# Attention's MLP norm: centring moved into the weights, moments by 32-column tiles of TensorE, roots spread by DMA

**Trace summary.** The page is one execution under the profiler, slowest core; times in us unless marked ns, Lnnn a source line. Parts: engine busy times, 40 slices in busy tenths (PEclk is TensorE's granted clock), DMA queues, the critical chain, the costliest instruction groups (busy, mean ns, idle before and its releaser), DMA issues.

```text
span 1551.1 us, 23691 instructions
## 1 busy us (share of the span) xinstructions
PE 1347.4 (87%) x8128; PEld 732.7 (47%) x8128; DVE 1207.2 (78%) x1755; ACT 1025.0 (66%) x1732; POOL 916.1 (59%) x476
## 2 busy tenths in 40 slices
PE   6786888687589889989988889999999999999987
PEld 2245677232133333333333455555555655555553
DVE  2895444378899999999995788888888888888862
ACT  4463344588545655555553788888889888888863
POOL 0357234002699999999982566555665565566540
PEclk9786899899899999999998999999999999999999
DMA  3401211101344334345531211111202121211100
GB/s 106 126 14 35 62 54 40 58 24 36 90 109 106 98 101 115 101 127 155 170 93 23 49 42 35 26 44 28 48 16 49 29 49 29 48 42 35 35 22 28
DMA packets 68188, 96.89 MB, mean 62 GB/s; under 512 B 13754, under 2 KB 28516, under 8 KB 67812
## 3 DMA queue, kind: packets, MB, share of 16 engines
q1 hardware_dynamic: 64612, 90.11, 21.9%
q0 software_dynamic: 2304, 4.74, 0.9%
q10 hardware_dynamic: 1152, 0.53, 0.1%
HBM read 63.86 MB, written 8.41 MB: 47 GB/s over the span
## 4 chain that ended last, share of the span: by engine, by line
PE 43%; DVE 16%; ACT 11%; issue 6%; POOL 2%; DMA 0%; DVEq 0%; ACTq 0%; SPq 0%; POOLq 0%
DVE ssm_state L1658 8%; PE at_two L1979 7%; PE glu_bank L1915 5%; DVE ssm_seen L1667 5%; PE at_one L2075 5%; ACT home_dt L2184 4%; PE glu_bank L1896 4%; PE ssm_bank L1340 4%; PE at_two L1957 4%; PE at_two L2009 3%; PE at_one L1987 3%; PE glu_bank L1941 2%; PE ssm_bank L1374 2%; POOL ssm_dbu L1559 2%; PE ssm_bank L1383 1%
## 5 line engine op out<-in xcount | busy, mean ns | idle before, releaser
L2194 POOL TENSOR_TENSOR at_direct<-at_direct,home_u 128x1024 f32<-128x1024 f32 x64 | 151.1, 2361 | 276.0 <-DVE home_u L2285 276.0
L1559 POOL TENSOR_TENSOR ssm_dbu<-ssm_dtu,ssm_b_all 128x1024 f32<-128x1024 f32 x128 | 298.5, 2363 | 23.8 <-DMA ssm_b_all<-ssm_b_rows 20.4
L1488 ACT ACTIVATE ssm_bank<-home_dt,ssm_decay 128x512 f32<-128x512 f32 x256 | 175.0, 691 | 155.9 <-DVE ssm_state L1658 154.2
L1340 PE MATMUL ssm_bank<-ssm_seen,ident 128*128 128x512 f32 x512 | 250.5, 614 | 30.3 <-DVE ssm_seen L1667 21.6
L1340 PEld LDWEIGHTS ssm_bank<-ssm_seen,ident 128*128 128x128 f32 x512 | 96.1, 194 | 152.8 <-issue 93.0
L1658 DVE TENSOR_TENSOR_SCAN ssm_state<-ssm_bank,ssm_carry,ssm_dbu 128x512 f32<-128x512 f32 x128 | 155.5, 1270 | 0.7 <-POOL ssm_dbu L1559 0.7
L1658 DVE TENSOR_TENSOR_SCAN ssm_state<-ssm_bank,ssm_dbu 128x512 f32<-128x512 f32 x128 | 147.6, 1206 | 4.1 <-POOL ssm_dbu L1559 2.9
L1979 PE MATMUL at_two<-home_u,at_hs 128*128 128x512 f32 x256 | 126.5, 617 | 7.6 <-ACT at_kT L2122 5.5
L2199 POOL TENSOR_TENSOR home_z<-home_z,at_inv 128x1024 f32<-128x1024 f32 x64 | 121.6, 1900 | 18.7 <-DVE at_inv L2296 18.7
L2322 DVE TENSOR_REDUCE at_peak<-at_scores 128x8 f32<-128x1024 f32 x64 | 78.2, 1223 | 62.3 <-PE at_scores L2042 51.0
L2205 POOL TENSOR_TENSOR at_direct<-at_direct,at_rnorm 128x1024 f32<-128x1024 f32 x64 | 122.0, 1906 | 0.2
(11 more groups left out here) (270 smaller groups left out, 3152.8 us busy)
## 6 DMA issues: line engine op xcount, KB each, us to landing
ssm_b_all<-ssm_b_rows SPq DMA_DIRECT2D x128, 256.0 KB, 3.4
at_v_mix<-at_v SPq DMA_DIRECT2D x112, 128.0 KB, 2.4
ssm_c_all<-ssm_b_rows SPq DMA_DIRECT2D x40, 256.0 KB, 3.6
at_hs<-branch SPq DMA_DIRECT2D x64, 128.0 KB, 2.3
moe_w<-in_moe_w SPq DMA_DIRECT2D x16, 256.0 KB, 6.0
home_z<-moe_to_experts SPq DMA_DIRECT2D x36, 64.5 KB, 1.8
x<-in_x SPq DMA_DIRECT2D x8, 256.0 KB, 3.5
branch<-moe_from_experts SPq DMA_DIRECT2D x8, 256.0 KB, 4.2
```

Of the source, the lines that this page charges most:

```text
L1340: last = nc.tensor.matmul(bank[Y0 + half][:], ident[:], seen[:, n % 2, half], start=n == 0, stop=n == STATES - 1)
L1488: nc.scalar.activation(bank[DA0 + half][:], chunk_of(dt[:, half], t), ACT.Exp, scale=decay[:, half, n:n + 1]).then_inc(r[f"da{half}"], 1)
L1559: nc.gpsimd.tensor_tensor(dbu[:, i % RING], dtu[:, t % 2], b_all[:, i % B_RING:i % B_RING + 1, :].broadcast_to([P, 2, CH]), ALU.mult).then ...
L2194: nc.gpsimd.tensor_tensor(direct[:, n % TURNED], direct[:, n % TURNED], crossed[n % 2], ALU.add).then_inc(s["added"], 1)
```

**Old kernel.**

| what | value |
|---|---|
| timed runs | 1536.86 us median of 3 (1533.64 to 1536.92) |
| profiled execution, its span from first to last instruction | 1551.1 us |
| PE busy | 1347.4 us, 87% |
| DVE busy | 1207.2 us, 78% |
| ACT busy | 1025.0 us, 66% |
| POOL busy | 916.1 us, 59% |
| mean granted clock of TensorE | 0.958 |
| share of PE in the chain that ended last | 43% |

**Computes.**

```python
for l in range(2):                      # x: (4, 1024, 128)
    h = shift_token(x)                  # upper half of the features comes from the token before
    q, k, v = split(h @ wqkv[l])        # 8 heads of 64, l2norm and rotary on q and k
    o = local_attention(q, k, v)        # windows of 64, own and previous window
    x = x + o @ wo[l]
    h = shift_token(x)
    mu = h.mean(-1, keepdims=True)
    var = h.var(-1, keepdims=True)
    h = (h - mu) / jnp.sqrt(var + 1e-05) * lg[l] + lb[l]
    a, g = jnp.split(h @ w1[l] + b1[l], 2, axis=-1)      # 341 columns each
    x = x + (a * jax.nn.gelu(g, approximate=False)) @ w2[l] + b2[l]
```

**Change tried.** The matmul that centred each chunk is gone. Instead `w1` is multiplied once by the centring matrix, in four pieces in steps 4 to 7. ScalarE squares the shifted rows themselves, at the head of its step (link 1). TensorE then forms the means of rows and squares by eight matmuls of 128 columns, each of which writes 32 partitions of bank 2. VectorE makes the variance from them at the head of its step (link 2), on 128 columns in place of 512. ScalarE takes the logarithm and the root at that size, two DMAs through DRAM spread the roots over all partitions, and link 3 multiplies them with the shifted rows. Waits are moved with it: the moments wait for the first product of the chunk before, and its third value matmul waits for the variance.

```diff
@@ -1700,6 +1700,9 @@
 TURNED = 3
 
 
+CENTRING_STEPS = (4, 5, 6, 7)
+
+
 def attend_operands(ctx, nc, mem):
 
     def sb(name, shape, dt=F32):
@@ -1756,7 +1759,7 @@
 
...
-       "wo attended centred squared variance logged rooted normed gates gelu values prod down branch summed "
+       "wo attended squared moments mean_squared varied floored logged rooted rows_stored spread normed centring_w centred_w gates gelu values prod down branch summed "
        "masks hs hs2 mixed0 mixed1 stored")
 
 
@@ -1794,8 +1797,11 @@
     total = sb("total", [P, 2, HEADS])
     inv = sb("inv", [P, 2, HEADS])
     power = sb("power", [P, CH])
-    ln = sb("ln", [P, CH])
+    squared_mean = sb("squared_mean", [P, TILE])
+    spread = sb("spread", [P, TILE])
+    root_rows = sb("root_rows", [P, TILE])
     rstd = sb("rstd", [P, CH])
+    roots_of_chunk = nc.dram_tensor("at_roots", (2, CH), F32, kind="Internal").ap()
     two = ctx.enter_context(nc.psum_tensor("at_two", [P, 2, CH], F32))
     scores = ctx.enter_context(nc.psum_tensor("at_scores", [P, 2, CH], F32))
     one = ctx.enter_context(nc.psum_tensor("at_one", [P, CH], F32))
@@ -1853,7 +1859,7 @@
                 sp.wait_ge(s["attended"], up_to(c))
                 k, q = c % CHUNKS, c // CHUNKS
                 if q >= 2:
-                    sp.wait_ge(s["centred"], up_to((q - 1) * CHUNKS - 1))
+                    sp.wait_ge(s["normed"], up_to((q - 1) * CHUNKS - 1))
                 of = chunk_of(branch, c)
                 sp.wait_ge(s["hs2"], 32 * c)
                 sp.dma_start(hs2[0:64, q % 2, k * CH:(k + 1) * CH], of[0:64]).then_inc(s["hs2"], 16)
@@ -1867,6 +1873,18 @@
                     sp.wait_ge(mixed[g % 2], mixes(g - 2))
                 sp.dma_start(v_mix[0:64, g % HELD], v[0:64, g % HELD]).then_inc(mixed[g % 2], 16)
                 sp.dma_start(v_mix[64:128, g % HELD], v[64:128, (g - 1) % HELD]).then_inc(mixed[g % 2], 16)
+            c = chunk_at(g, 2)
+            if c is not None:
+                sp.wait_ge(s["rooted"], up_to(c))
+                if c >= 1:
+                    sp.wait_ge(s["spread"], 16 * c)
+                sp.dma_start(roots_of_chunk[c % 2].rearrange("(j t) -> j t", t=TILE), root_rows[0:P:32]
+                             ).then_inc(s["rows_stored"], 16)
+                if c >= 1:
+                    sp.wait_ge(s["normed"], up_to(c - 1))
+                sp.wait_ge(s["rows_stored"], 16 * (c + 1))
+                sp.dma_start(rstd[:], roots_of_chunk[c % 2:c % 2 + 1].partition_broadcast(P)
+                             ).then_inc(s["spread"], 16)
             c = chunk_at(g, 7)
             if c is not None and c >= LAYER_CHUNKS:
                 sp.wait_ge(s["branch"], up_to(c))
@@ -1897,18 +1915,27 @@
                                     start=m == 0, stop=m == 3)
         last.then_inc(s["wo"], 1)
 
-    def centring(c):
+    def centred_weights(layer, m):
+
+        pe.wait_ge(s["folded"], 1)
+        n = layer * 2 + m
+        if n:
+            pe.wait_ge(s["centred_w"], n)
+        nc.tensor.matmul(glu[0][:, 0:HID], centre[:], w1[:, layer, m * HID:(m + 1) * HID], start=True, stop=True
+                         ).then_inc(s["centring_w"], 1)
+
+    def moments(c):
         pe.wait_ge(s["hs2"], up_to(c, 32))
-        pe.wait_ge(s["attended"], up_to(c))
-        nc.tensor.matmul(glu[WO_BANK][:], centre[:], sequence(hs2, c), start=True, stop=True
-                         ).then_inc(s["centred"], 1)
-
-    def variance(c):
         pe.wait_ge(s["squared"], up_to(c))
         if c >= 1:
-            pe.wait_ge(s["prod"], up_to(c - 1, PARTS_OF_HID))
-        nc.tensor.matmul(glu[VARIANCE_BANK][:], mean[:], power[:], start=True, stop=True
-                         ).then_inc(s["variance"], 1)
+            pe.wait_ge(s["prod"], (c - 1) * PARTS_OF_HID + 1)
+        else:
+            pe.wait_ge(r["ready"], up_to(2 * SEQS - 1))
+        for n, of in enumerate((sequence(hs2, c), power)):
+            for j in range(PER_CHUNK):
+                last = nc.tensor.matmul(glu[VARIANCE_BANK][32 * j:32 * j + 32, n * TILE:(n + 1) * TILE],
+                                        mean[:, 0:32], of[:, j * TILE:(j + 1) * TILE], start=True, stop=True)
+        last.then_inc(s["moments"], 1)
 
     def up(c, m, p, to):
         first, size = HID_PARTS[p]
@@ -1918,10 +1945,12 @@
 
     def gates(c):
         pe.wait_ge(s["normed"], up_to(c))
-        pe.wait_ge(s["logged"], up_to(c))
+        pe.wait_ge(s["varied"], up_to(c))
         if c == 0:
-            pe.wait_ge(s["folded"], 1)
+            pe.wait_ge(s["centred_w"], 2 * LAYERS)
         for p in range(PARTS_OF_HID):
+            if p == 1 and c >= 1:
+                pe.wait_ge(s["prod"], up_to(c - 1, PARTS_OF_HID))
             if p == 2 and c >= 1:
                 pe.wait_ge(s["branch"], up_to(c - 1))
             up(c, 1, p, GATE_BANK[p]).then_inc(s["gates"], 1)
@@ -1932,6 +1961,8 @@
                 pe.wait_ge(s["gelu"], c * PARTS_OF_HID + p + 2)
             else:
                 pe.wait_ge(s["prod"], c * PARTS_OF_HID + 1)
+                if c + 1 < ALL_CHUNKS:
+                    pe.wait_ge(s["varied"], up_to(c + 1))
             up(c, 0, p, VALUE_BANK[p]).then_inc(s["values"], 1)
 
     def down(c, parts):
@@ -1964,8 +1995,6 @@
             values(chunk_at(g, 5), (0, 1))
         if chunk_at(g, 6) is not None:
             values(chunk_at(g, 6), (2,))
-        if chunk_at(g, 3) is not None:
-            variance(chunk_at(g, 3))
 
         if real(g):
             if opens(g):
@@ -1990,7 +2019,9 @@
         if chunk_at(g, 0) is not None:
             to_rows(chunk_at(g, 0))
         if chunk_at(g, 1) is not None:
-            centring(chunk_at(g, 1))
+            moments(chunk_at(g, 1))
+        if g in CENTRING_STEPS:
+            centred_weights(*divmod(g - CENTRING_STEPS[0], 2))
         if chunk_at(g, 6) is not None:
             down(chunk_at(g, 6), (0, 1))
         if chunk_at(g, 7) is not None:
@@ -2079,12 +2110,12 @@
             last.then_inc(s["av"], 1)
 
     def root(c):
-        act.wait_ge(s["variance"], up_to(c))
-        nc.scalar.activation(ln[:], glu[VARIANCE_BANK][:], ACT.Ln, bias=EPS_LN).then_inc(s["logged"], 1)
+        act.wait_ge(s["floored"], up_to(c))
+        nc.scalar.activation(spread[:], spread[:], ACT.Ln, bias=EPS_LN).then_inc(s["logged"], 1)
         act.wait_ge(s["logged"], up_to(c))
         if c >= 1:
-            act.wait_ge(s["normed"], up_to(c - 1))
-        nc.scalar.activation(rstd[:], ln[:], ACT.Exp, scale=-0.5).then_inc(s["rooted"], 1)
+            act.wait_ge(s["rows_stored"], 16 * c)
+        nc.scalar.activation(root_rows[:], spread[:], ACT.Exp, scale=-0.5).then_inc(s["rooted"], 1)
 
     def gelus(c):
         if c >= 1:
@@ -2100,7 +2131,15 @@
             act.wait_ge(s["added"], up_to(g - 2))
         nc.scalar.activation(square[g % 2], qk[g % 2], ACT.Square).then_inc(s["square"], 1)
 
+    def squares_of_rows(c):
+        act.wait_ge(s["hs2"], up_to(c, 32))
+        if c >= 1:
+            act.wait_ge(s["moments"], up_to(c - 1))
+        nc.scalar.activation(power[:], sequence(hs2, c), ACT.Square).then_inc(s["squared"], 1)
+
     def scalar_step(g):
+        if chunk_at(g, 1) is not None:
+            squares_of_rows(chunk_at(g, 1))
         n = g - OUT
         if real(n):
             act.wait_ge(s["av"], up_to(n))
@@ -2166,14 +2205,8 @@
                 if not opens(g - HELD + 1):
                     act.wait_ge(mixed[(g - HELD + 1) % 2], mixes(g - HELD + 1))
             nc.scalar.activation(v[:, g % HELD], one[:], ACT.Copy).then_inc(s["v_copied"], 1)
-        c = chunk_at(g, 1)
-        if c is not None:
-            act.wait_ge(s["centred"], up_to(c))
-            if c >= 1:
-                act.wait_ge(s["variance"], up_to(c - 1))
-            nc.scalar.activation(power[:], glu[WO_BANK][:], ACT.Square).then_inc(s["squared"], 1)
-        if chunk_at(g, 3) is not None:
-            root(chunk_at(g, 3))
+        if chunk_at(g, 2) is not None:
+            root(chunk_at(g, 2))
         n = g - VALUE
         if real(n):
             act.wait_ge(s["pT"], up_to(n))
@@ -2185,6 +2218,11 @@
                                  ACT.Copy).then_inc(s["pT_copied"], 1)
         if real(g):
             squares(g)
+        if g in CENTRING_STEPS:
+            layer, m = divmod(g - CENTRING_STEPS[0], 2)
+            act.wait_ge(s["centring_w"], layer * 2 + m + 1)
+            nc.scalar.activation(w1[:, layer, m * HID:(m + 1) * HID], glu[0][:, 0:HID], ACT.Copy
+                                 ).then_inc(s["centred_w"], 1)
 
     def gpsimd_step(g):
         n = g - NORM
@@ -2245,6 +2283,20 @@
                                            b1[0:size, c // LAYER_CHUNKS, 0, p:p + 1], hidden[p][0:size],
                                            ALU.add, ALU.mult).then_inc(s["prod"], 1)
 
+    def spreads(c):
+        of_mean, of_square = (glu[VARIANCE_BANK][:, n * TILE:(n + 1) * TILE] for n in range(2))
+        dve.wait_ge(s["moments"], up_to(c))
```

(17 more changed lines are left out.)

**Estimate beforehand.** TensorE was taken to bound the attention block, busy 97.66 of 100 us. A net loss of 2.45 us per chunk, 15 times, less some slack, plus about 2 us for weights gave some 31 us: 1568 us, range 1542 to 1584.

**Outcome.** The edit cost 3.8% of the run time.

The changed kernel takes 1596.57 us (median of 4 runs, 1595.69 to 1597.02), the kernel before 1536.89 us in the same comparison. The ratio is 1.0381, with a 95% interval of 1.0368 to 1.0394: slower by 59.7 us, and outside the forecast range.

What follows compares the result with a forecast made beforehand.

Steps and rivals of the forecast that it cites:

- Link 1: Attention block step: moments wait for the previous chunk's first product, squares for shifted rows; about 1.9 us lost per chunk.
- the moments themselves: Sixteen short TensorE passes of 128 columns added per chunk, estimated at 0.8 to 1.6 us.
- Link 2: Attention block step: third value matmul waits for VectorE's subtraction and three small operations; about 1.2 us lost per chunk.
- Link 3: Attention block step: loses the variance matmul and ScalarE's long roots; about 0.65 us won per chunk.
- The two DMAs: DMAs that spread the roots over the partitions: they have most of a step and should hide.
- The weights and the slack: Whole-kernel terms: about 2 us added for the weights, and some unsized slack that the longer steps give back.

**Why the prediction was wrong.**

The prediction said 1568 us, 31 us slower; the time is 1596.57 us, 59.7 us slower. The direction and two of its three terms per chunk held, the third had the wrong sign. The terms are those of three consecutive steps of the pipeline, links 1, 2 and 3 of a chunk of 512 tokens.

**What bounds the kernel: right for the steps of links 1 and 2, not for link 3.** The prediction had TensorE bound the kernel. Before the change it was busy 97.66 of 100 us, and the new waits ahead of its matmuls lengthened links 1 and 2. In link 3 of the changed kernel VectorE alone leads, from the sums to the peak.

**The main cause of the outcome: three new delays, one in each of three steps, none of them long alone.** In link 1 TensorE can make the moments only when a product of VectorE has ended, and that product is late itself where a DMA lands late; in link 2 its third value product waits for VectorE's variance; in link 3 VectorE's multiply is slowed by GpSimd. Per chunk the changed kernel takes +1.41, +1.33 and +0.95 us in them. The fourteen whole chunks hold 50.1 of the 59.4 us by which the attention block grew, and one more link 1, the last, holds 6.2.

**Link 1 (forecast +1.9 us, measured +1.41): right in kind.** The prediction had the turning of the probabilities late by the moments behind the first product of the chunk before, and by the squares at the head of ScalarE's step. The moments do wait for that product: it ended at 1267.59 us and they began at 1267.73. By the trace this part is 0.91 us. The squares wait for the DMA of the shifted rows, 0.70 to 1.05 us in eight of twelve chunks, which cost at most 0.2 us each, and 1.73 to 2.53 us in four, which cost 0.8 to 1.6 us each; 0.49 us in the mean. With the squares at their old place and the moments at the end of TensorE's step the link went from 11.92 to 10.51 us, its length of before, and the kernel took 1574.70 us: 21.9 us from this alone. The forecast put the moments themselves at 0.8 to 1.6 us; they cost 0.65 us for sixteen passes.

The prediction priced the last link 1 like the others. There TensorE stood for 5.92 us, the granted clock was 0.50 behind it, and the step took 14.43 us in place of 8.21: 2.0 us of that is the late product, 4.2 the moments and the slower work behind it. With squares and moments moved back it took 8.20.

In this trace a pass of 512 columns takes 0.43 us (0.86 for two), so sixteen passes of 128 columns one after the other would be 1.72 us, an estimate. They took 0.65 us, 2.6 times less. The Trainium skill, TensorEngine Tiling (Array Packing), Overview, gives up to four times where a dimension is at most 32; the trace agrees that such passes overlap, by 2.6 here.

**Link 2 (forecast +1.2 us, measured +1.33): right.** The prediction had the third value product wait for three small operations of VectorE. VectorE does three operations of 0.3 us behind its subtraction, and TensorE's third value product waits for them, 20.3 us in all 15 times. With the variance made one step earlier, where VectorE was idle, the link went back to 9.46 us in the steady chunks and the kernel took 1577.57 us, 19.0 us less. That the same operations cost next to nothing at another place (0.20 us in the mean of link 1) shows that it was their place, not their time.

**Link 3 (forecast -0.65 us, measured +0.95): this is the step that failed.** The prediction had "Link 3 loses the variance matmul and ScalarE's long roots: about 0.65 us won". It took VectorE to nearly fill that step, and had no term for the multiply there, whose first operand the change moves. Two things were wrong:

- The multiply went from 0.69 to 1.71 us. Its first operand moved from PSUM to SBUF, so both are in SBUF, and GpSimd's tensor operation runs beside it. In the chunk shown GpSimd's operation runs to 1290.08 us; the multiply begins at 1288.93 and ends at 1290.64, 0.56 us after it. That is less than the 0.69 us that it takes alone, so it had done little until GpSimd was done. In the two chunks with GpSimd idle it took 0.69 us, and with the operand back in PSUM, all else kept, 0.65 us beside a busy GpSimd. That run gave back 1.07 us of the step and 12.9 us of the time (1583.67 us).
- Even so the step would have won next to nothing. With the multiply short it took 8.86 us, against 8.98 before. VectorE's own operations fill it end to end, so what TensorE and ScalarE lost there was worth 0.12 us, not 0.65.

The Trainium skill, SBUF — State Buffer, Who interferes with whom, says that a VectorE instruction with two SBUF inputs contends with a GpSimd instruction that reads SBUF, and that one with at most one SBUF input doesn't. The Trainium skill, SBUF — State Buffer, SBUF: two separate sides, says that whichever starts first holds the shared ports for the whole instruction while the other is fully blocked. The trace agrees on the inputs: 1.71 us with two, 0.65 with one. On the blocking it nearly does: a full block would make the multiply 1.84 us (an estimate: 1.15 us until GpSimd is done and 0.69 alone), 0.13 us more than measured, and GpSimd's next operation took 2.35 us where it takes 1.90 in most steps.

**The two DMAs: right.** The prediction had them hidden. VectorE waited for the roots in 2 of 16 chunks, 6.7 us in all, and as much in the kernel before, for ScalarE.

**The weights and the slack: two smaller terms, mis-sized.** The centring of the weights was put at 2 us and measured 0.6. Fifteen times 2.45 us and these 2 make 38.8 us, and 31 was forecast: the prediction took off 7.8 us for slack that the longer steps would give back, with no row behind it. Link 0, the only step without new work, gave back 0.4 us in fourteen chunks. The attention block lost 2.5 us more behind the last peak.

**The sum.** Forecast per chunk 2.45 us, measured 3.68. Links 1 and 2 came out 0.36 us below the forecast together, link 3 1.60 us above, of which 1.07 us are the slowed multiply and 0.53 us the overrated win. Over the block the term for link 3 was forecast at -9.8 us and measured +14.2: 24 of the 28.7 us by which the forecast fell short. Link 1's total, 24.6 us with the last one against a forecast of 28.5, came out near it in part by luck, as the last one cost 6.2 us where the forecast had 1.9 for it as for the others.

**What stays open.** Squares and moments were not moved one without the other, so the split of link 1 into 0.49 and 0.91 us is read from the trace and not shown by a run. With the multiply reading PSUM, the variance one step earlier, the squares at their old place and the moments ahead of the scores, all at once, the kernel still took 1550.68 us, 14 us over the one before. The profile places these 14 us (8.4 in whole chunks, 3.3 in the last two steps with a peak, 1.6 behind them, 0.6 in the centring), but no run takes them away.

**What to carry to other kernels.**

When an operand moves from PSUM to SBUF, count the SBUF inputs of the VectorE instruction and see what GpSimd does at that moment: the same multiply went from 0.69 to 1.71 us, and GpSimd's own operation from 1.90 to 2.35. In a pipeline where TensorE, VectorE and ScalarE are each at some 80% or more, a matmul or a small operation is worth what its place in each engine's order makes of it: four operations of 0.3 us cost 1.33 us per chunk ahead of a waiting matmul and 0.20 in the idle time one step earlier. And before undoing a wait by moving an instruction, see what gap that instruction filled: the third value product moved later gave back 0.48 us of 1.33. An instruction at the head of an engine's step that waits for a DMA costs little while the DMA is early (at most 0.2 us in eight chunks) and passes on whole microseconds when it is late (0.8 to 1.6 us in four).

**What the runs showed of the hardware that was not expected.**

- A multiply of 128 x 512 float32 values on VectorE, both inputs in SBUF, took 1.70 to 1.72 us in 14 chunks beside GpSimd and 0.69 us in 2 without it; with one input in PSUM 0.64 to 0.69 us in either case.
- Sixteen passes of 128 columns that each write 32 partitions, on four column groups in turn, took 0.65 us; one pass of 512 columns takes 0.43 us.
- The steps of such a pipeline repeat to 0.02 us from chunk to chunk (12.64 to 12.66 us for link 0 in all 12 chunks of the changed kernel), except where a DMA's landing ends the wait: link 1 of the changed kernel varied from 11.39 to 13.20 us, and is 9.99 to 10.00 or 11.02 to 11.03 us once the squares stand at their old place and the moments at the end of the step.
- In the last link 1 TensorE stood for 5.92 us, and its granted clock was 0.50 (1.2 GHz) in the 3 us behind that. The same turning of the probabilities took 1.97 us there and 1.09 us at a granted clock of 1.00.
